# Feed-forward with int8 conversion, a written-out loop, and the gates computed behind the opening

**Profile.** One profiled execution on the slowest core, in us unless ns is written; L12 is line 12 of the kernel. 1 busy time (PEld: TensorE's weight loads), 2 busy tenths in 40 slices (PEclk: granted clock), 3 DMA queues, 4 the chain that ended last, 5 costly groups with the idle time before them and its releaser, 6 DMA issues.

```text
span 1009.6 us, 12417 instructions
## 1 busy us (share of the span) xinstructions
PE 809.5 (80%) x4438; PEld 448.1 (44%) x4438; DVE 669.1 (66%) x1031; ACT 524.2 (52%) x732; POOL 164.7 (16%) x130
## 2 busy tenths in 40 slices
PE   6688999999867257899999977378989999871745
PEld 3343333333337246788888843123333333331224
DVE  6477888888422778655555357386888888516786
ACT  2246767776732124566666421125777677741843
POOL 1062200000000089311100066302020000000000
PEclk9789999999975559999999987557999999975977
DMA  8953543333006222344340069652334343000002
GB/s 270 255 226 87 130 127 87 99 115 65 3 26 228 87 65 98 117 129 129 125 145 22 21 223 370 213 117 64 83 81 117 80 137 96 2 1 0 0 1 83
DMA packets 56967, 109.16 MB, mean 108 GB/s; under 512 B 7706, under 2 KB 30106, under 8 KB 55379
## 3 DMA queue, kind: packets, MB, share of 16 engines
q1 hardware_dynamic: 48258, 95.11, 30.9%
q0 software_dynamic: 3072, 8.39, 2.7%
q10 hardware_dynamic: 5584, 4.98, 1.5%
HBM read 68.08 MB, written 39.86 MB: 107 GB/s over the span
## 4 chain that ended last, share of the span: by engine, by line
PE 62%; DVE 18%; ACT 7%; DMA 5%; issue 5%; SPq 2%; POOL 1%; DVEq 0%; ACTq 0%; POOLq 0%
PE ps L819 11%; PE ps L803 9%; PE ps L920 8%; PE ps L909 7%; PE ps L792 6%; DVE arena L1327 4%; PE ps L738 3%; PE ps L728 3%; ACT arena L1096 3%; PE ps L751 2%; DMA arena<-ctxT 1%; PE ps L746 1%; PE ps L879 1%; DVE k_stack L1529 1%; PE ps L1006 1%
## 5 line engine op out<-in xcount | busy, mean ns | idle before, releaser
L1327 DVE TENSOR_REDUCE arena<-ps 128x2 f32<-128x1024 f32 x256 | 310.3, 1222 | 88.6 <-PE ps L792 84.8
L1096 ACT ACTIVATE arena<-ps 128x1024 f32<-128x1024 f32 x256 | 259.7, 1023 | 97.1 <-PE ps L803 97.0
L819 PE MATMUL ps<-arena 128*32 128x512 f32 x1024 | 142.2, 628 | 6.7 <-ACT arena L1096 6.3
L792 PE MATMUL ps<-k_stack,q_stack 49*128 49x512 f32 x512 | 114.9, 451 | 22.3 <-ACT arena L1096 9.6
L803 PE MATMUL ps<-q_stack,k_stack 51*128 51x512 f32 x512 | 129.2, 505 | 3.5 <-DVE arena L1327 3.3
L920 PE MATMUL ps<-q_stack,k_stack 128*128 128x256 f32 x768 | 106.5, 290 | 18.9 <-DVE k_stack L1529 13.9
L920 PEld LDWEIGHTS ps<-q_stack,k_stack 128*128 128x128 f32 x768 | 102.3, 196 | 28.7 <-DVE k_stack L1529 16.5
L803 PEld LDWEIGHTS ps<-q_stack,k_stack 51*128 51x128 f32 x512 | 48.9, 189 | 139.5 <-issue 119.3
L909 PE MATMUL ps<-k_stack,q_stack 128*128 128x512 f32 x384 | 103.7, 407 | 2.4 <-DVE k_stack L1510 2.4
L1529 DVE TENSOR_TENSOR k_stack<-arena,k_stack 128x512 fp32r<-128x512 f32 x64 | 50.9, 795 | 81.9 <-ACT k_stack L1157 81.9
L649 POOL DMA_INDIRECT arena<-normalised,rev_i x32 | 32.9, 1029 | 303.3 <-DVE rev_i L1486 222.9
(11 more groups left out here) (200 smaller groups left out, 965.8 us busy)
## 6 DMA issues: line engine op xcount, KB each, us to landing
arena<-L_ffn_W SPq DMA_DIRECT2D x16, 1024.0 KB, 7.3
q_stack<-q_parts SPq DMA_DIRECT2D x64, 192.0 KB
k_stack<-k_parts SPq DMA_DIRECT2D x64, 192.0 KB
k_parts<-arena SPq DMA_DIRECT2D x16, 512.0 KB, 4.9
q_parts<-arena SPq DMA_DIRECT2D x16, 512.0 KB, 2.8
values<-arena SPq DMA_DIRECT2D x6, 1024.0 KB, 7.1
arena<-values SPq DMA_DIRECT2D x6, 1024.0 KB, 6.5
arena<-ctxT SPq DMA_DIRECT2D x8, 512.0 KB, 9.5
```

The lines of the kernel that those rows point to most:

```text
L792: ins = nc.tensor.matmul(ps[:, bank(L, name) + i, :], qs[rows, u, pr, qt * P:(qt + 1) * P], ks[rows, u, pr, :], start=True, stop=True)
L819: ins = nc.tensor.matmul(ps[GW * j:GW * (j + 1), PV, :], v_augs[b % 2][:, k, HU * u + j, :], pt[:, k, j, :], start=k == 0, stop=k == TB - 1)
L1096: nc.scalar.activation(pt[:, k, pr:HU:HP, :], ps[:, bank(L, name):bank(L, name) + 2, :], ACT.Exp, scale=DH ** -0.5).then_inc(s("a_pair"), 1)
L1327: v.tensor_reduce(nmax[:, pr:HU:HP, qt], ps[:, bank(L, name):bank(L, name) + 2, :], axis=AX.X, op=ALU.max, negate=True).then_inc(s("d_pair ...
```

**Old kernel.**

| what | us |
| --- | --- |
| median of three runs | 1001.06 |
| the profiled execution's own time | 1011.29 |
| its span in the profile | 1009.6 |
| busy in the span: TensorE / VectorE / ScalarE / GpSimd | 809.5 / 669.1 / 524.2 / 164.7 |
| first pair of exponentials of the first attention starts | 64.9 |
| scale of x known, first conversion starts | 927.6 |
| first gate matmul, batches 0 to 3 | 932.9, 942.7, 951.9, 961.1 |
| scale of h known, first conversion of h starts | 975.1 |
| last matmul ends, end of the span | 1005.5, 1009.6 |

**Task.**

```python
x = x + jnp.tanh(g_xattn[0]) * _L0_xattn_ref(_layernorm(x), ctx, ctx, mask, ...)
x = x + jnp.tanh(g_ffn[0]) * _L0_ffn_ref(_layernorm(x), Wr, W1, W2)      # top-2 of 8 experts
x = x + jnp.tanh(g_xattn[1]) * _L1_xattn_ref(_layernorm(x), ctx, ctx, ...)
x = x + jnp.tanh(g_ffn[1]) * _L1_ffn_ref(_layernorm(x), clip_x, clip_down, w_gate, w_up, w_down)

def _act_fake_quant(x, clip_factor):
    scale = jax.nn.sigmoid(clip_factor) * jnp.max(jnp.abs(x)) / QMAX      # QMAX = 127
    return jnp.clip(_ste_round(x / scale), -QMAX - 1.0, QMAX) * scale
# _L1_ffn_ref: w_* are rounded to 8 bits per row as well (_weight_fake_quant)
xq = _act_fake_quant(x, clip_x[0])
gate, up = xq @ wq_gate.T, xq @ wq_up.T
h = _act_fake_quant(jax.nn.silu(gate) * up, clip_down[0])
return h @ wq_down.T
```

**Modification.** The sigmoid becomes an exponential of the negated factor on ScalarE, with the addition of one and the reciprocal on VectorE. It and the tanh move to the end of the opening, and VectorE's scaling of the output biases by the gates moves behind the second step of the attention's loop. Rounding to 8 bits is done by writing an int8 tile and copying it to bf16: batch 0 of x on VectorE, the others on GpSimd. The up stage is written out for all four batches, with three PSUM banks each for gate and up, two buffers for the rounded and the turned x, the next batch's turn inside the tiles of this one, and the maximum split into tiles 0 to 3 and 4 to 5. In the down stage batches 0 and 2 are converted on VectorE and 1 and 3 on ScalarE, in two passes each; each parity of batches has its own PSUM banks, and GpSimd adds x.

```diff
@@ GpSimd
+            def round_x(b):
+                nc.gpsimd.tensor_scalar(qx_i, xn_all[:, TB * b:TB * (b + 1), :], small[:, 5:6], 0.0, ALU.mult, ALU.add).then_inc(s("p_qi"), 1)
+                g.wait_ge(s("p_qi"), b)
+                if b >= 2:
+                    g.wait_ge(s("pe_qt"), b - 1)
+                nc.gpsimd.tensor_copy(qx_b[b % 2], qx_i).then_inc(s("p_qx"), 1)
...
+            for b in range(NB):
+                for i in range(2):
+                    g.wait_ge(s("d_ym"), 2 * b + i + 1)
+                    y = y_sb[b % 2][:, 2 * i:2 * i + 2, :]
+                    nc.gpsimd.tensor_tensor(y, y, x_res[:, b * TB + 2 * i:b * TB + 2 * i + 2, :], ALU.add).then_inc(s("p_y"), 1)
@@ TensorE
+            GATE, UP = (2, 3, 6), (4, 5, 7)
...
+                    n = NI * b + it
+                    if n >= 3:
+                        pe.wait_ge(s("a_si"), n - 2)
...
-                if not last:
-                    turn(b + 1)
+                    if it == 3 and b + 1 < NB:
+                        turn(b + 1)
             turn(0)
-            with pe.Fori(0, NB - 1) as b:
+            for b in range(NB):
                 up(b)
-            up(NB - 1, last=True)
...
                 for half in range(2):
-                    pe.wait_ge(s("d_ym"), 2 * b + half + 1)
+                    if b >= 2:
+                        pe.wait_ge(s("d_ym"), 2 * (b - 2) + half + 1)
@@ ScalarE
                         if name == ("Q", 0, 1):
                             root(1, TB, NT)
-                        if name == ("kc", 1, 1):
-                            act.wait_ge(s("gates_in"), 16 * 4)
-                            nc.scalar.activation(clip_sig[:, :], clip_raw[:, :], ACT.Sigmoid).then_inc(s("a_small"), 1)
-                            nc.scalar.activation(gates[:, :], gates_raw[:, :], ACT.Tanh).then_inc(s("a_small"), 1)
+                    act.wait_ge(s("gates_in"), 16 * 4)
+                    nc.scalar.activation(clip_sig[:, :], clip_raw[:, :], ACT.Exp, scale=-1.0)
+                    nc.scalar.activation(gates[:, :], gates_raw[:, :], ACT.Tanh).then_inc(s("a_small"), 1)
...
+            for b in (1, 3):
                 h = hT_all[:, :, b * S:(b + 1) * S]
-                nc.scalar.activation(h, h, ACT.Copy, bias=MAGIC, scale=small[:, 7:8]).then_inc(s("a_h1"), 1)
-                if b % 2 == 0:
-                    take_h(b - 1)
-            take_h(NB - 1)
+                if b == 3:
+                    act.wait_ge(s("a_hq"), 1)
+                nc.scalar.activation(h_i[1], h, ACT.Copy, scale=small[:, 7:8]).then_inc(s("a_hi"), 1)
+                act.wait_ge(s("a_hi"), b // 2 + 1)
+                if b == 3:
+                    act.wait_ge(s("pe_y"), 4)
+                nc.scalar.copy(hq_b[1], h_i[1]).then_inc(s("a_hq"), 1)
@@ VectorE
+            link(v.tensor_scalar(qx_i, xn_all[:, 0:TB, :], small[:, 5:6], 0.0, ALU.mult, ALU.add))
+            v.tensor_copy(qx_b[0], qx_i).then_inc(s("d_qx"), 1)
...
+                    if it == HDVE:
+                        dve.wait_ge(s("d_h"), n)
+                        top(48 + b, b, 0, HDVE)
+                    elif it == 1 and b:
+                        top(51 + b, b - 1, HDVE, NI)
...
             round_h(0)
-            round_h(1)
-            for b in range(NB):
-                if 2 <= b + 1 < NB:
-                    round_h(b + 1)
+            take_h(0)
+            dve.wait_ge(s("d_hq"), 1)
+            round_h(2)
+            down(0)
+            take_h(2)
+            for b in range(1, NB):
                 down(b)
```

More of the change, by code:

```diff
@@ L24 @@
 I32 = mybir.dt.int32
+I8 = mybir.dt.int8
 ALU = mybir.AluOpType
@@ L50 @@
 NI = (II + P - 1) // P
+HDVE = 4
 ILAST = II - (NI - 1) * P
@@ L324, in build_program @@
         at[0] = NT * D
-        qx32 = carve(TB * D, TB, D)
-        qx_b = carve(TB * D, TB, D, dt=BF16)
-        qxT_b = carve(KD * S, KD, S, dt=BF16)
+        qx_b = [carve(TB * D, TB, D, dt=BF16) for _ in range(2)]
+        qxT_b = [carve(KD * S, KD, S, dt=BF16) for _ in range(2)]
+        qx_i = carve(TB * D // 4).bitcast(I8).rearrange("p (t d) -> p t d", t=TB)
         sil = carve(2 * S, 2, S)
@@ L331, in build_program @@
         hT_all = carve(NI * NB * S, NI, NB * S)
+        h_i = [carve(NI * S // 4).bitcast(I8).rearrange("p (i n) -> p i n", i=NI) for _ in range(2)]
         hq_b = [arena[:, i * NI * S // 2:(i + 1) * NI * S // 2].bitcast(BF16).rearrange("p (i n) -> p i n", i=NI) for i in range(2)]
@@ L563, in _ @@
                 for i in range(2):
-                    sp.wait_ge(s("d_y"), 2 * b + i + 1)
+                    sp.wait_ge(s("p_y"), 2 * b + i + 1)
                     sp.dma_start(out_v[b][:, 2 * i:2 * i + 2, :], y_sb[b % 2][:, 2 * i:2 * i + 2, :]).then_inc(s(f"out_done{b % 2}"), 16)
@@ L662, in _ @@
             attention(1)
+            def round_x(b):
[4 more added lines that the diff above has]
+                nc.gpsimd.tensor_copy(qx_b[b % 2], qx_i).then_inc(s("p_qx"), 1)
+                g.wait_ge(s("p_qx"), b)
+            g.wait_ge(s("d_qx"), 1)
+            round_x(1)
+            for b in range(NB - 1):
+                if b + 2 < NB:
+                    round_x(b + 2)
+            for b in range(NB):
[3 more added lines that the diff above has]
+                    nc.gpsimd.tensor_tensor(y, y, x_res[:, b * TB + 2 * i:b * TB + 2 * i + 2, :], ALU.add).then_inc(s("p_y"), 1)
         @block.tensor
@@ L667, in _ @@
             pe.sem_inc(s("pe_w2"), NF)
-            pe.sem_inc(s("pe_y"), 2)
             pe.wait_ge(s("p_ident"), 1)
@@ L967, in turn, with up @@
             def turn(b):
-                pe.wait_ge(s("a_q3"), b + 2)
+                if b:
+                    pe.wait_ge(s("p_qx"), b)
+                else:
+                    pe.wait_ge(s("d_qx"), 1)
+                if b >= 2:
+                    pe.wait_ge(s("a_qt"), b - 1)
                 for k in range(KD):
                     for i in range(TB):
-                        ins = nc.tensor.transpose(ps[:, 0, :].bitcast(BF16)[:, k * S + i * P:k * S + (i + 1) * P], qx_b[:, i, k * P:(k + 1) * P], ident_bf[:, :])
+                        ins = nc.tensor.transpose(ps[:, b % 2, :].bitcast(BF16)[:, k * S + i * P:k * S + (i + 1) * P], qx_b[b % 2][:, i, k * P:(k + 1) * P], ident_bf[:, :])
                 ins.then_inc(s("pe_qt"), 1)
-            def up(b, last=False):
+            GATE, UP = (2, 3, 6), (4, 5, 7)
+            def up(b):
                 pe.wait_ge(s("a_qt"), b + 1)
                 for it in range(NI):
-                    pe.wait_ge(s("a_si"), NI * b + it + 1)
+                    n = NI * b + it
+                    if n >= 3:
+                        pe.wait_ge(s("a_si"), n - 2)
                     for k in range(KD):
-                        ins = nc.tensor.matmul(ps[:, 2 + it % 2, :], gT[:, k, it * P:(it + 1) * P], qxT_b[:, k, :], start=k == 0, stop=k == KD - 1)
+                        ins = nc.tensor.matmul(ps[:, GATE[n % 3], :], gT[:, k, it * P:(it + 1) * P], qxT_b[b % 2][:, k, :], start=k == 0, stop=k == KD - 1)
                     ins.then_inc(s("pe_g"), 1)
-                    pe.wait_ge(s("d_h"), NI * b + it + 1)
+                    if n >= 3:
+                        pe.wait_ge(s("d_h"), n - 2)
                     for k in range(KD):
-                        ins = nc.tensor.matmul(ps[:, 4 + it % 2, :], uT[:, k, it * P:(it + 1) * P], qxT_b[:, k, :], start=k == 0, stop=k == KD - 1)
+                        ins = nc.tensor.matmul(ps[:, UP[n % 3], :], uT[:, k, it * P:(it + 1) * P], qxT_b[b % 2][:, k, :], start=k == 0, stop=k == KD - 1)
                     ins.then_inc(s("pe_u"), 1)
-                if not last:
-                    turn(b + 1)
+                    if it == 3 and b + 1 < NB:
+                        turn(b + 1)
             turn(0)
-            with pe.Fori(0, NB - 1) as b:
+            for b in range(NB):
                 up(b)
-            up(NB - 1, last=True)
             spread(2, 6, 1)
@@ L1005, in down @@
                         for it in range(NI):
-                            ins = nc.tensor.matmul(ps[:, 2 + half, j * D:(j + 1) * D], hq_b[i][:, it, tile * P:(tile + 1) * P], dT[:, it, :], start=it == 0, stop=it == NI - 1)
+                            ins = nc.tensor.matmul(ps[:, 2 + 2 * i + half, j * D:(j + 1) * D], hq_b[i][:, it, tile * P:(tile + 1) * P], dT[:, it, :], start=it == 0, stop=it == NI - 1)
                     ins.then_inc(s("pe_y"), 1)
@@ L1016, in _ @@
             act.sem_inc(s("a_gelu"), 2)
-            act.sem_inc(s("a_si"), 2)
-            act.sem_inc(s("a_q3"), 1)
             for dst, name in ((wkT, "Wk"), (bk, "bk"), (wvT, "Wv"), (wqT, "Wq"), (bq, "bq")):
@@ L1192, in _ @@
             root(4)
[L1194 to L1203, removed]
@@ L1205, in turn @@
             def turn(b):
                 act.wait_ge(s("pe_qt"), b + 1)
-                nc.scalar.activation(qxT_b[:, :, :].rearrange("p k n -> p (k n)"), ps[:, 0, :].bitcast(BF16), ACT.Copy).then_inc(s("a_qt"), 1)
-            def up(b, last=False):
```

(64 more changed lines are left out.)

**Predicted.** It saw the opening bound by the clip factors' load, the up stage by VectorE, the down stage by conversions. 7 + 1.3 + 3.5 + 10 = 22 us, a little taken off, gave 981 us, 8 times in 10 between 972 and 991.

**After the run.** The kernel now needs 1.4% less time.

The changed kernel took 991.24 us, the median of five runs (985.22 to 999.10); the kernel before, now also with five runs, took 1004.80 us. The ratio is 0.986 with a 95% interval of 0.9819 to 0.9901. The forecast of 981 us from 1001.06 us was a ratio of 0.980; 0.986 of the same start is 987 us, inside the range of 972 to 991. About two thirds of the expected gain came.

The account below looks back on a forecast made before the run.

Parts of the forecast that it names:

- Down stage, to the last matmul: Down stage: with two passes and both buffers filled at once, batch 1 follows batch 0 directly; last ends near 994, not 1005.5 us.
- The tail: End of the down stage: GpSimd's addition costs 0.6 us more than VectorE's (1.27 against 0.69), within the 10 us counted.
- The opening: Opening of the first attention: 7 us gained without ScalarE's 15.77 us wait for clip factors; no later wait for another transfer.
- A second table: Opening, with gates and factors taken at its end: some 2 us for a second table are possible.
- Up stage: Feed-forward's up stage: about 7.9 instead of 9.25 us per batch, 3.5 us gained, plus 1.3 from batch 0's shorter conversion.
- The other side: Feed-forward: GpSimd needs over 20 us per batch's rounding and copy, turns wait, 1012 us; slower by over 1% given 0.03.

**Why the prediction had the right direction, and a third of its gain was missing.**

The main cause of the gain is the conversion of h in the down stage, in two passes on two engines that work apart. From the scale of h to the end of the program it took 34.5 us before the change and 28.2 us with it; with the three passes put back alone it took 34.2 us, and the kernel's ratio to the one before rose from 0.986 to 0.9932 (the two intervals meet at 0.9901). Next come the up stage (47.5 to 43.0 us) and the opening (made alone, a ratio of 0.9958, 4.2 us).

The forecast's terms, 7 us for the opening, 4.8 for the up stage and 10 for the down stage with its tail, came to 4.2, 4.6 and 6.3 us in the profiles. It had taken off some 2 us for conversions to and from 8 bits, which then cost no more than the float passes. That these 2 us made up for a part of what two missed steps lost was luck, and the range of 972 to 991 us was wide enough for the rest.

- **Down stage, to the last matmul: right.** The forecast had the last matmul near 994 instead of 1005.5 us, 11.5 us less; it came 10.9 us nearer to the scale of h (30.5 to 19.6). Both buffers were filled at once and batch 1 followed batch 0 directly, as forecast.
- **The tail: a step that failed.** The forecast gave GpSimd's addition 0.6 us more than VectorE's and nothing else. From the last matmul to the end it took 4.1 us before and 8.6 us after, 4.6 us more. Of these, 2.9 us stand behind the last addition: GpSimd's drain, the instruction that closes its program, lasts until 5.3 us after it, where the last store had landed 2.1 us after it. The other 1.7 us are the additions themselves, 1.26 us each (one of them 2.72 us) where VectorE took 0.69, and VectorE's products, which wait for the buffer of y until its store has landed. With the additions back on VectorE alone the last one ended 22.3 instead of 22.7 us behind the scale of h, and the program 24.9 instead of 28.2. So in the profiles 3.3 us were lost by putting the last work of the program on GpSimd; the ratio, 0.9824 against 0.986, points the same way, with intervals that overlap.
- **The opening: a step that failed.** The forecast was 7 us, since it saw nothing later in the opening that waits for another transfer. The first exponentials came 4.2 us earlier. The instruction that ScalarE came to next waited 14.28 us itself, for the store of batch 1's keys, whose buffer the keys of batch 3 take. Before the change that wait lay hidden behind the one for the clip factors: there the store landed at 40.7 us and the clip factors at 43.4, so that only 2.7 us stood open, which the trace of the kernel before could have told. A part of the 4.2 us is chance: the changed kernel's profile was 0.7 us ahead already at the projection before this wait (31.06 against 31.75), and with the new opening and the same buffers five profiles have the first exponentials between 60.4 and 62.4 us, against 64.3 and 64.9 in the two with the old one. With the keys of batch 3 put into another buffer the first exponentials came 8.1 us earlier than before, so that the forecast's 7 us were about right but for this store. What such a kernel would gain at the end was not shown, since a store held it at the third step instead.
- **A second table: not needed.** The forecast allowed 2 us; the exponential, the tanh and the attention's exponentials stand behind one load of 1.28 us. The Trainium skill has exp and tanh in one table set ("ScalarE: Activation LUTs", Table sets: the hidden batching unit), and the trace agrees. The Trainium skill also gives 2.66 us for a switch of sets, with a drain ("ScalarE: Activation LUTs", What ACT_TABLE_LOAD costs); here the exponential began 0.01 us behind the 1.28 us of the load, and the measurement decides.
- **Up stage: right in size, wrong in one reason.** Forecast: 7.9 us per batch, and 3.5 + 1.3 us gained; measured: 7.90 us and 4.6. But the third PSUM bank, which the forecast named beside the clipping, has no part in the pace: with two banks the batches stayed 7.90 us apart. VectorE's products and maxima (7.85 us) set it. That its clipping (0.68 us per batch) and the waits for ScalarE's rounding were what stood between is read from the two traces and was not tested by a run of its own. The hardware loop loaded the silu's table in each pass (1.28 us, from 942.54 us), but beside a maximum on VectorE (3.35 us, from 942.40), so that writing the loop out took nothing off the path there. Of the gain 1.6 us lie in front of the first gate matmul (5.4 to 3.8), 0.9 between it and the last product, and 2.1 behind the last product, where only a third of the last maximum is left. The 0.9 is small because the gate matmuls now run further ahead of the products: up to the first of batch 3 the gain was 3.3 us, and from there to the last product 2.4 us were lost.
- **The other side: far off.** GpSimd was to need over 20 us for a batch's rounding and copy; it took 1.11 + 1.04 us.

**What to carry to other kernels.**

Before a wait is moved away, look at the next instruction of that engine's queue and at its own semaphores: a second transfer can end almost as late. As a wait it shows in the profile only when the first is gone, but the time at which its transfer lands can be read there before. An engine that has the last work of a program can hold its end: look in the trace for how long its drain lasts behind its last instruction (here 5.3 us on GpSimd, under 0.1 us on VectorE), and keep that much other work behind it. A round trip of float arithmetic that exists only to round can be replaced by a conversion to an integer type and back. Here that left two passes of three, at the same cost for each, and as a global scale held up everything behind it, the last matmul came 6.9 us earlier than with three.

**What the runs showed of the hardware.**

- GpSimd's drain at the end of the block ended 5.3 to 5.4 us behind its last instruction in all eight traces: behind additions (991.8 to 997.0 us in the changed kernel), behind the rounding of x (931.3 to 936.7 us, in the run with the additions on VectorE), and in the kernel before, far from its end, behind an addition too (739.1 to 744.3 us). In the changed kernel the drains of VectorE, ScalarE and TensorE ended within 0.1 us of their engines' last instructions (VectorE's at 989.9 us, its last product at 989.8).
- Passes to and from int8 cost no more than those between floats: on VectorE 1.82 us to int8 and 1.76 us back for 128x3072 elements (1.82 and 1.76 us for the float passes of the kernel before), on ScalarE 2.86 and 2.75 us (2.85 and 2.76). GpSimd rounded 128x1024 elements to int8 in 1.11 us, while its normalisation of 128x256 elements to f32 takes 1.23 us in the same trace.
- VectorE and GpSimd held each other up in the down stage. In the changed kernel the addition that started at 981.14 us, 0.16 us behind a conversion on VectorE of 1.75 us, took 2.72 us instead of 1.26; in the run with three passes for h put back VectorE's pass that started at 975.65 us, during an addition, took 2.71 us instead of 1.76. The Trainium skill says that the two share a pair of ports, that some modes of VectorE take it for a whole instruction, and that the one that comes second is blocked ("SBUF — State Buffer", Who interferes with whom). Both traces agree. From the changed kernel's instructions on the line of the additions (duration min/median/max in ns, first and last start):

```profile
L685 POOL TENSOR_TENSOR arena<-arena,x_res x8: 1262/1270/2722, 978.7 to 990.5; 128x512 f32<-128x512 f32 x8
```

- The second attention, the same code everywhere, took from 271.0 us (three passes) to 282.6 us (the changed kernel's profiled execution) between the standard deviations at its two ends. It goes with the granted clock between 690 and 710 us (1.00 is 2.4 GHz, 0.50 is 1.2 GHz): 0.66 at 282.6 us, 0.70 at 280.5 (keys in the other buffer), 0.74 at 278.7 (the kernel before), 0.83 at 277.9 (two PSUM banks), 0.91 at 275.6 (the opening alone), and 1.00 at 275.0, 274.9 and 271.0. This stage alone moves a profile by more than most parts of the change, which is why the parts were read by stages and the totals by many runs.
